# Spectral mixing layers on one core: full products before tile pairs, a transposition through seven banks, and a loop body for two images

**Profile.** How to read it: one execution, slowest core, us unless ns; L and a number is a source line. 1 busy time by engine, 2 the same in 40 slices (tenths; PEclk the granted TensorE clock), 3 DMA queues, 4 the chain that set the end, 5 groups by cost and what they waited for, 6 DMA issues and landing times.

```text
span 5686.9 us, 123651 instructions
## 1 busy us (share of the span) xinstructions
PE 5425.8 (95%) x45904; PEld 3009.7 (53%) x45904; DVE 3290.1 (58%) x5597; ACT 1738.4 (31%) x3376; POOL 2864.6 (50%) x2310
## 2 busy tenths in 40 slices
PE   6999999999999999999999999999999999999999
PEld 4464464645646455474554745547455474554745
DVE  5665656656566565655656556565565655656556
ACT  2232232322323223232232323323233232332322
POOL 3826628165281653817437174371743717447173
PEclk9999999999999999999999999999999999999999
DMA  4022040220402204022030210302103031120301
GB/s 102 5 51 50 1 100 2 51 50 1 100 1 51 50 1 100 1 54 47 10 91 2 62 39 17 84 1 70 31 25 75 1 78 24 33 68 1 92 10 45
DMA packets 569933, 238.42 MB, mean 42 GB/s; under 512 B 561008, under 2 KB 563056, under 8 KB 569328
## 3 DMA queue, kind: packets, MB, share of 16 engines
q1 hardware_dynamic: 569328, 230.07, 17.0%
HBM read 129.36 MB, written 100.66 MB: 40 GB/s over the span
## 4 chain that ended last, share of the span: by engine, by line
PE 93%; DVE 3%; issue 2%; ACT 1%; DMA 0%; SPq 0%; POOL 0%; DVEq 0%; ACTq 0%; POOLq 0%
PE bank L454 55%; PE bank L430 6%; PE bank L633 6%; PE bank L445 5%; PE bank L575 3%; PE bank L647 3%; PE bank L645 3%; PE bank L569 2%; PE bank L447 2%; PE bank L567 2%; PE bank L568 2%; PE bank L623 2%; DVE S L720 1%; PE bank L625 1%; DVE S L722 1%
## 5 line engine op out<-in xcount | busy, mean ns | idle before, releaser
L454 PE MATMUL bank<-S,M 64*64 64x512 f32 (+1 forms) x15552 | 1830.1, 555 | 59.9 <-DVE S L722 30.5
L454 PE MATMUL bank<-O,M 64*64 64x512 f32 (+1 forms) x15552 | 1827.1, 556 | 1.6
L720 DVE SCALAR_TENSOR_TENSOR S<-bank,prm,S 128x512 f32<-128x512 f32 x1152 | 858.0, 745 | 1351.4 <-PE bank L454 1351.4
L680 ACT ACTIVATE O<-bank,prm 128x512 f32<-128x512 f32 (+1 forms) x1296 | 803.2, 650 | 2307.9 <-PE bank L454 2270.3
L454 PEld LDWEIGHTS bank<-S,M 64*64 64x64 f32 x15552 | 736.1, 133 | 1030.8 <-issue 1007.1
L454 PEld LDWEIGHTS bank<-O,M 64*64 64x64 f32 x15552 | 739.8, 132 | 826.7 <-issue 808.6
L393 POOL TENSOR_SCALAR S<-S,prm 128x1024 f32<-128x1024 f32 (+1 forms) x432 | 1132.8, 2622 | 0.9
L385 POOL TENSOR_TENSOR mark<-const 1x1 f32<-1x1 f32 x576 | 108.0, 187 | 1686.1 <-PE bank L454 1407.6
L722 DVE SCALAR_TENSOR_TENSOR S<-bank,prm,S 128x512 f32<-128x512 f32 x1152 | 864.9, 751 | 40.5
L396 POOL TENSOR_SCALAR S<-S,prm 128x512 f32<-128x512 f32 x384 | 597.2, 1555 | 0.0
L359 POOL TENSOR_TENSOR w_in<-w_in,const 128x768 f32<-128x768 f32 x16 | 23.5, 1468 | 1047.9 <-DMA par_in<-par 1047.9
(11 more groups left out here) (73 smaller groups left out, 5098.3 us busy)
## 6 DMA issues: line engine op xcount, KB each, us to landing
T<-x SPq DMA_DIRECT2D x68, 768.0 KB, 8.9
T<-x SPq DMA_DIRECT2D x34, 1536.0 KB, 14.1
out<-ring_own SPq DMA_DIRECT2D x256, 192.0 KB, 3.1
out<-O SPq DMA_DIRECT2D x240, 192.0 KB, 3.0
w_in<-w SPq DMA_DIRECT2D x48, 384.0 KB, 2.9
hw_in<-hw SPq DMA_DIRECT2D x16, 144.0 KB, 2.6
out<-O SPq DMA_DIRECT2D x16, 144.0 KB, 2.2
const<-consts SPq DMA_DIRECT2D x1, 889.0 KB, 11.4
```

What stands on the lines that cost most here:

```text
L454: return mm(o[c * NB:(c + 1) * NB, 0:n], m[r * NB:(r + 1) * NB, col:col + NB], v[r * NB:(r + 1) * NB], start=start, stop=stop)
L680: act.activation(O1[s % 2][0:rows, t, 0:n], mix_bank(t)[0:rows, 0:n], ACT.Relu, bias=bias).then_inc(o1_ready, 1)
L720: dve.scalar_tensor_tensor(v, y, q[0:rows, hi:hi + 1], v, ALU.max, ALU.add).then_inc(upper_added, 1)
```

**Old kernel.**

| what | value |
|---|---|
| median of 3 runs | 5698.69 us (5688.72 to 5703.94) |
| profiled execution, own time | 5688.84 us |
| its span in the profile | 5686.9 us |
| mean granted TensorE clock | 0.996 of full speed |
| PE busy | 5425.8 us (95%) |
| DVE, POOL, ACT busy | 3290.1 (58%), 2864.6 (50%), 1738.4 us (31%) |
| chain that ended last, by engine | PE 93%, DVE 3%, issue 2%, ACT 1% |

**Reference program.**

```python
xs = rfft2(x, axes=(1, 2)).reshape(B, H, W // 2 + 1, 8, 96)      # layers 0 to 2
xr, xi = xs.real, xs.imag
o1r = relu(ein(xr, w1[0]) - ein(xi, w1[1]) + b1[0])
o1i = relu(ein(xi, w1[0]) + ein(xr, w1[1]) + b1[1])
o2r = ein(o1r, w2[0]) - ein(o1i, w2[1]) + b2[0]
o2i = ein(o1i, w2[0]) + ein(o1r, w2[1]) + b2[1]
x = irfft2(softshrink(o2r, 0.01) + 1j * softshrink(o2i, 0.01)) + x
# layer 3: f = fft2(x); Xh = f.real - f.imag; o2 = ein(relu(ein(Xh, w1) + b1), w2) + b2
#          x = ifft2(softshrink(o2, 0.01)).real + x
```

**Modification.** Stage B makes all 18 lower and upper tiles first and then the nine part-b tiles. T goes by parts: 16 lower and upper parts, the edges, then 8 part-b parts, each in one bank of a ring of seven (the edges have an eighth), with a copy of its own by ACT or DVE and a wait of its own; C begins when the lower and upper parts and the edges are copied, and waits for the part-b copies later. The loop runs over the 8 blocks, with the body written out for the two images; the wait counts come from the block's register and a constant for the image. The loop of the DMA-issuing engine (SyncE) stays over 16 units.

```diff
+class Unit:
+    def __init__(self, block, image, n_img):
+        self.block, self.image, self.n_img = block, image, n_img
+    def __add__(self, n):
+        return Unit(self.block, self.image + n, self.n_img)
+    def __mul__(self, n):
+        return self.block * (self.n_img * n) + self.image * n
...
+def b_tile(j):
+    return divmod(j, 2) if j < 2 * N_G else (j - 2 * N_G, 2)
...
-    g, i = divmod(j, 3)
+    g, i = b_tile(j)
...
-def t_takes(g, e):
-    return g - (e == 1 and g > EDGES)
+PLAIN = [g for g in range(N_G) if g != EDGES]
+T_TILES = [(g, t) for g in PLAIN for t in range(2)] + [(EDGES, 0)] + [(g, 2) for g in PLAIN]
+T_EDGE = T_TILES.index((EDGES, 0))
+T_BANKS = (0, 1, 2, 7, 3, 4, 5)
+N_TT = len(T_TILES)
+def t_engine(q):
+    return 0 if q <= 4 or q % 2 == 0 else 1
+def t_copies(q, e):
+    return sum(t_engine(i) == e for i in range(q + 1))
+def t_place(q):
+    return q - (q > T_EDGE)
+T_FREED = [max([n + 1 for n in range(N_TILE - MLP_BANKS, N_TILE) if 8 - MLP_BANKS + n % MLP_BANKS == b] + [1]) for b in T_BANKS]
...
-        def t_bank_a(g, e):
-            return bank[:, (0, 3)[t_index(g) % 2] + e, :]
-        def t_bank_b(g):
-            return bank[:, (2, 7)[t_index(g) % 2], :]
-        T_EDGE = bank[:, 6, 0:2 * CB]
+        def t_bank(q):
+            return bank[:, 6 if q == T_EDGE else T_BANKS[t_place(q) % len(T_BANKS)], :]
         def c_bank(j):
-            return bank[:, 4 + j % 4, :]
+            return bank[:, (6, 7, 3, 4)[j % 4], :]
...
             def inverse(u):
-                for g in range(N_G):
+                for q, (g, t) in enumerate(T_TILES):
                     p, n = GROUPS[g]
-                    if g == EDGES:
+                    o = t_bank(q)
+                    if q == T_EDGE:
...
-                    pe.wait_ge(mlp_taken, u * N_TILE + first_tile(N_STEP - 1 if g == 1 else N_COMPLEX + g + 1))
-                    plain = [b for b in range(g) if b != EDGES]
-                    if len(plain) >= 2:
+                    if t_place(q) < len(T_BANKS):
+                        pe.wait_ge(mlp_taken, u * N_TILE + T_FREED[t_place(q)])
+                    else:
+                        before = t_place(q) - len(T_BANKS)
+                        before += before >= T_EDGE
+                        pe.wait_ge(t_taken[t_engine(before)],
+                                   u * t_copies(N_TT - 1, t_engine(before)) + t_copies(before, t_engine(before)))
+                    if t < 2:
+                        pe.wait_ge(mlp_taken, u * N_TILE + first_tile(N_COMPLEX + g + 1))
+                    v = part_b(g) if t == 2 else SA[:, p + t * n:min(p + (t + 1) * n, KW), :]
+                    for i in range(v.shape[1]):
+                        last = pe.transpose(o[:, i * P:(i + 1) * P], v[:, i, :], mat["identity"])
+                    last.then_inc(t_done, 1)
...
-                for e in range(2):
-                    pe.wait_ge(t_taken[e], (u + 1) * t_takes(N_G, e))
                 for j in range(N_C):
+                    needed = {0: T_EDGE, 1: T_EDGE + 2, 2: T_EDGE + 3, 3: T_EDGE + 4, (P - CB) // 4: N_TT - 1}.get(j)
+                    if needed is not None:
                         for e in range(2):
+                            pe.wait_ge(t_taken[e], u * t_copies(N_TT - 1, e) + t_copies(needed, e))
...
-            with pe.Fori(0, n_unit) as u:
-                forward(u)
-                layers(u)
-                inverse(u)
+            with pe.Fori(0, n_blk) as block_of:
+                for image in range(n_img):
+                    u = Unit(block_of, image, n_img)
+                    forward(u)
+                    layers(u)
+                    inverse(u)
```

More of the change, by code:

```diff
@@ L58, with __rmul__ @@
 PREPARE_AT = (4, 6)
+class Unit:
[5 more added lines that the diff above has]
+        return self.block * (self.n_img * n) + self.image * n
+    def __rmul__(self, n):
+        return self * n
 def first_tile(s):
@@ L233, in mlp_bank @@
             return bank[:, 8 - MLP_BANKS + n % MLP_BANKS, :]
-        def t_index(g):
-            return g - (g > EDGES)
-        def t_bank_a(g, e):
-            return bank[:, (0, 3)[t_index(g) % 2] + e, :]
-        def t_bank_b(g):
-            return bank[:, (2, 7)[t_index(g) % 2], :]
-        T_EDGE = bank[:, 6, 0:2 * CB]
+        def t_bank(q):
+            return bank[:, 6 if q == T_EDGE else T_BANKS[t_place(q) % len(T_BANKS)], :]
         def c_bank(j):
-            return bank[:, 4 + j % 4, :]
+            return bank[:, (6, 7, 3, 4)[j % 4], :]
         def d_banks(k):
@@ L271, in take_c, with take_turn @@
                  c_bank(j).rearrange("p (c h) -> p h c", h=P)).then_inc(c_taken[e], 1)
-        def take_turn(copy, g, e):
+        def take_turn(copy, q, e):
+            g, t = T_TILES[q]
             p, n = GROUPS[g]
[L276 to L282, removed]
+            im, at = NSUM - 2 + p, t * n
+            if q == T_EDGE:
+                last = copy(ZT[:, :, 0:2], t_bank(q)[:, 0:2 * CB].rearrange("p (s c) -> p c s", c=CB))
+            elif t < 2:
+                m = min(n, KW - p - at)
+                part = t_bank(q).rearrange("p (s c) -> p c s", c=P)[:, :, 0:m]
+                copy(ZT[:, 0:P - CB, im + at:im + at + m], part[:, CB:P])
+                last = copy(ZT[:, :, p + at:p + at + m], part[:, 0:CB])
+            else:
+                part = t_bank(q).rearrange("p (s h c) -> p c h s", h=2, c=NB)
                 if p + 2 * n <= KW:
@@ L376, in prepare_hartley @@
                 pool.tensor_tensor(hpar_in[:, :], hpar_in[:, :], mat["hpar_mul"], ALU.mult).then_inc(hw_scaled, 1)
-                pool.wait_ge(hw_scaled, u + 1)
+                pool.wait_ge(hw_scaled, u * 1 + 1)
                 pool.tensor_tensor(hprm[:, :], hpar_in[:, :], mat["hpar_add"], ALU.add).then_inc(hw_ready, 1)
@@ L401, in _ @@
             pool.wait_ge(const_loaded, 16)
[L402 to L416, removed]
+            with pool.Fori(0, n_blk) as block_of:
+                for image in range(n_img):
+                    u = Unit(block_of, image, n_img)
+                    scale_weights(u, 0)
+                    place_weights(u, 0)
+                    for s in range(N_STEP):
+                        layer, i = divmod(s, N_G)
+                        add_bias(u, s)
+                        if 0 <= s - FOLD_AT < NCHUNK:
+                            fold(pool, s - FOLD_AT, u + 1)
+                        if layer + 1 < NLAYER and i == PREPARE_AT[0]:
+                            scale_weights(u, layer + 1)
+                        if layer + 1 < NLAYER and i == PREPARE_AT[1]:
+                            place_weights(u, layer + 1)
+                        if layer + 1 == NLAYER and i == PREPARE_AT[0]:
+                            prepare_hartley(u)
+                    pool.wait_ge(mlp_taken, u * N_TILE + N_TILE)
         @block.tensor
@@ L434, in forward @@
                 for j in range(N_B):
-                    g, t = divmod(j, 3)
+                    g, t = b_tile(j)
                     p, n = GROUPS[g]
                     if g == EDGES and t == 0:
-                        pe.wait_ge(edge_zeroed, u + 1)
+                        pe.wait_ge(edge_zeroed, u * 1 + 1)
                     if j >= 8:
@@ L462, in wait_for_mix @@
                     else:
-                        pe.wait_ge(hw_ready, u + 1)
+                        pe.wait_ge(hw_ready, u * 1 + 1)
                 if layer == 0:
-                    behind = max(j for j in range(N_B) if (j + 5) % 8 < 3) if g == 0 else 3 * g + 2
+                    behind = max(j for j in range(N_B) if (j + 5) % 8 < 3) if g == 0 else 0
                     for e in range(2):
-                        pe.wait_ge(b_taken[e], u * b_copies(N_B - 1, e) + b_copies(max(behind, 3 * g + 2), e))
+                        pe.wait_ge(b_taken[e], u * b_copies(N_B - 1, e) + b_copies(max(behind, 2 * N_G + g), e))
                 elif g == EDGES:
@@ L611, in inverse @@
                         for k, m in enumerate((mat["edge_lower"], mat["edge_upper"])):
-                            o = T_EDGE[:, k * CB:(k + 1) * CB]
-                            mm(o, SA[:, k, :], mat["edge_a"], start=True, stop=False)
-                            last = mm(o, SB[:, 0, :], m, start=False, stop=True)
+                            mm(o[:, k * CB:(k + 1) * CB], SA[:, k, :], mat["edge_a"], start=True, stop=False)
+                            last = mm(o[:, k * CB:(k + 1) * CB], SB[:, 0, :], m, start=False, stop=True)
@@ L615, in inverse @@
                         last.then_inc(t_done, 1)
                         continue
-                    pe.wait_ge(mlp_taken, u * N_TILE + first_tile(N_STEP - 1 if g == 1 else N_COMPLEX + g + 1))
-                    plain = [b for b in range(g) if b != EDGES]
-                    if len(plain) >= 2:
-                        for e in range(2):
-                            pe.wait_ge(t_taken[e], u * t_takes(N_G, e) + t_takes(plain[-2] + 1, e))
-                    for i in range(min(2 * n, KW - p)):
```

(110 more changed lines are left out.)

**Estimate beforehand.** TensorE was taken to bound the kernel, with 93% of the chain of waits. Terms of 40, 45 and 28 us sum to 113 us, leaving 5586 us; with a little allowed for returning waits, 5590 us, range 5550 to 5640.

**After the run.** The kernel now needs 2.5% less time.

The changed kernel takes 5549.62 us (median of 4 runs, 5548.12 to 5551.09) against 5695.87 us (5688.72 to 5703.94) before: a ratio of 0.9745, with a 95% interval of 0.973 to 0.9759. That is 146 us less, where 109 us were forecast, and the time lies 0.4 us under the low end of the forecast's range, 5550 us. The profiled executions have spans of 5548.8 us and 5686.9 us, 138 us apart; the profiled run of before was among the quickest of its runs, so the spans account for 138 of the 146 us.

What follows compares the result with a forecast made beforehand.

Steps and rivals of the forecast that it cites:

- H transform: H transform: each alternation of full and pair products costs about 0.33 us; eight of nine vanish, some 40 us.
- 4 us had been held back: Whole kernel: a little allowed for waits that return, between the 5586 us left by the sum and the predicted 5590 us.
- Transposition: Transposition to next transform: waits for freed banks (1.41 us) and last copy (1.37 us) go; 2.8 us a unit, some 45 us.
- Loop: Turn of the unit loop: TensorE stands 3.53 us, ended only by issue; eight of sixteen turns vanish, 28 us.
- The danger named: 36 steps: wait counts from two loop terms hold TensorE 0.25 us each; 144 us lost, about 5730 us; slower 0.03.

Runs made afterwards that it cites:

- run 30: No run label: "30 us" follows "traced run", the changed kernel with its loop put back to one unit a turn, 5604.9 us.

**Why the gain was a third larger than forecast.**

The main cause of the measured gain is the one forecast: TensorE sets the end of this kernel, and three kinds of stops of TensorE were taken away. Over 16 units the traces give 56 us for the waits of the transposition, 44 us for the alternation of full and pair products in the H transform, 31 us for eight pauses at turns of the loop, 5 us for the lower clock behind turns and 2 us in the inverse H transform, together 138 us of span. Against the forecast's terms of 45, 40 and 28 us the transposition with the transform behind it gave 13 us more, the H transform 4 us and the loop 8 us; 4 us had been held back, and the last 8 us are the difference between medians and traced runs. All other work kept its time: the 36 steps take 241.32 us a unit in both kernels.

- **H transform: right.** The forecast took 0.33 us for each alternation between full products and pairs, and 2.6 us a unit. Measured: 25.06 us before, 22.29 us after, 2.77 us a unit, so 0.346 us each. With three alternations instead of one the stage took 22.98 us, which is 22.29 + 2 x 0.346. The Trainium skill says on the page "TensorEngine Tiling (Array Packing)", under "Tiling Modes", key properties: "Changing tiling mode (not just tile) drains the TensorE". The traces fit that: a change there and back cost 0.346 us here.
- **Transposition: the mechanism right, the size too small.** The forecast added the two idle times printed before TensorE's rows, 1.41 and 1.37 us, and took 2.8 us a unit. Measured: 14.75 us became 11.24 us, 3.51 us a unit, and 0.10 us in the inverse H transform behind it. The step that failed is the reading of those idle times as the whole price. They are counted from the end of the last product's record, which is about 0.27 us long where the next transpose would have followed after 0.11 us. With VectorE sharing the copies from the first part on there was one such wait, 0.54 us printed and 0.76 us lost; with the inverse transform held back until all copies were done, 0.80 us printed and 0.96 us lost. From start to start the two waits of before cost 1.57 and 1.52 us. A third stop of 0.27 us stood in no bracket and was left out; together that is 3.36 of the 3.51 us. The forecast also held back 4 us overall for waits that would return; in the traced run none did.
- **What takes the waits away.** Starting the inverse H transform only behind all copies cost 1.06 us a unit, 17 us in all. Letting VectorE share the copies from the first part on cost 0.76 us a unit, as VectorE is still shrinking the results of the last steps of mixing (its first copy began 3.4 us after the first transpose). Cutting seven banks to four cost only 0.32 us. So the early start and the free engine for the first copies weigh more than the seven banks. The three come to 2.1 of 3.6 us; the copying by parts, which all these runs kept, was not tried alone, so that it brings the rest is not shown.
- **Loop: a term was missing.** The forecast counted the pause at the turn, 3.53 us, eight times, 28 us. The pause was worth 31 us, 3.8 us each by the stage's length. What was missing is the clock: behind 9 of the 15 turns of before, TensorE ran at 0.50 of full speed for some of the first microseconds of the W transform, and that transform took 24.6 to 25.8 us instead of 23.24 us. Between two written-out images TensorE does not stop, and the clock stayed at 1.00 in all eight. With the loop alone put back, the kernel took 5604.9 us, 55 us more than the changed kernel; in the traced run 30 us of that are the eight pauses and 20 us the lower clock, which then followed all 15 turns. The loop is therefore worth 36 us by the difference of the traces before and after, and 51 us of span when it alone is put back; how many turns are followed by the lower clock makes the difference.
- **The danger named did not come.** Wait counts made from two loop terms were to hold up the steps by 0.25 us each in the worst case. The steps take 241.32 us as before.
- **What stays open.** The medians differ by 146 us, the traced runs by 138 us. The runs of before spread over 15 us, those of after over 3 us, and the clocks on record point to the turns: of the executions of the kernel before with a recorded mean granted clock, the one of 5688.84 us had 0.996, four of 5689.81 to 5693.92 us 0.995, two of 5694.36 and 5697.83 us 0.994, and one of 5699.77 us 0.993, while all four of after had 0.997. Only one of the runs of before was traced, so which pauses the lower clock followed in the others is not shown. What fills the pause at a turn was not tested either. The traces have a pointer: in all 37 turns of the three traces (before, after, loop alone put back) a packet of 16 KB on an instruction queue (q8 on the page) starts 2.5 to 2.9 us before the first product of the W transform and lands 1.5 to 1.9 us before it, and before seven of the eight written-out images no packet of this queue comes in the 4 us ahead. That TensorE stands because its instructions have to be fetched anew would fit this.

**What to carry to other kernels.**

Where TensorE sets the end, take the price of a stop from the distance between the first products of two stages, not from the idle time printed before a row. Sort products by their shape in the array, full ones first, and count the alternations: each had a fixed price here. A turn of a loop costs its pause and, often, a slow start behind it, so writing the body out twice can gain more than the pauses it removes.

**What the runs showed of the hardware.**

The pauses that were followed by a lowered TensorE clock were short: 3.4 to 3.8 us of idle time at a turn, and about 3.0 us at a wait on VectorE with no turn at all. In most cases the granted clock was 0.50 when work began again; in others it was still 1.00 for up to 1.5 us (the W transform of the changed kernel that began at 2790.87 us had 1.00 for 1.1 us and 0.50 behind that). The W transform behind it took 1.4 to 3.0 us more, which at half speed means some 3 to 6 us of work at that level, an estimate. The share of pauses hit varied without a reason that the rows show: 9 of 15 before, 6 of 7 after, 6 or 7 of 7 in four other runs with the loop of the change, 15 of 15 with the loop alone put back, 4 of 15 with a pause also put in before the second image. The Trainium skill's page "TensorE: Matmul & The Clock Gate", Part 1, knows these two levels, 1.2 and 2.4 GHz, as idle and busy, and says that the watching does not start anew with the kernel. The levels agree with the 0.50 and 1.00 of these traces; that the phase decides which pauses are hit would fit the varying shares, but the shares alone do not show it.

The loop's turn itself was dear: TensorE stood 3.4 to 3.8 us in every turn, "issue" in the profile, whether the body held one unit or two.
